# The low half of the convolution's input, computed by VectorE instead of GpSimd

### Which function is being tuned?

```
x = x + conv_block(group_norm(x))          # depthwise 3x3, bn, relu, prune, 1x1, bn, relu, prune
t = tokens(x)                              # each image becomes 784 tokens of 128
t = t + attn(layer_norm(t))                # u >= threshold for q, k, v; causal score > 0.1; mask @ v
t = t + moe(layer_norm(t))                 # top 2 of 8 experts, 128 -> 512 -> gelu -> 128, gated
```

### What does the change do?

The subtraction leaves GpSimd's body. VectorE does it, with the same operands, right after the attention sum of the step, in the midst of the routing; in step 0 it stands between the making of the taps and the block scales. Every signal keeps its meaning: `xlo_ready` still releases the store and the next normalisation. GpSimd's body is left with the row sends.

```diff
--- before.py
+++ after.py
@@ -544,12 +544,6 @@
             table_end = pool.to_reg(2 * TOKENS - 1)
 
             def body(step):
-                if step.image(0):
-
-                    i, _, u = step.image(0)
-                    gate("xhi_ready", i + 1)
-                    G.tensor_tensor(padx[:, 1, 1:1 + SIDE, 1:1 + SIDE], xn64[:, :].rearrange("p (h w) -> p h w", w=SIDE),
-                                    padx[:, 0, 1:1 + SIDE, 1:1 + SIDE], ALU.subtract).then_inc(S["xlo_ready"], 1)
                 if not step.image(4):
                     return
                 i, j, u = step.image(4)
@@ -1252,6 +1246,12 @@
                                 pc[:, :].rearrange("p (h c) -> p h c", h=2)[:, :, 0:HALF].rearrange("p h (q t) -> p t h q", t=NT),
                                 x1[:, u, :].rearrange("p (h q t) -> p t h q", h=2, t=NT), ALU.add).then_inc(S["t2_ready"], 1)
 
+            def low_plane(i):
+
+                dve.wait_ge(S["xhi_ready"], i + 1)
+                V.tensor_tensor(padx[:, 1, 1:1 + SIDE, 1:1 + SIDE], xn64[:, :].rearrange("p (h w) -> p h w", w=SIDE),
+                                padx[:, 0, 1:1 + SIDE, 1:1 + SIDE], ALU.subtract).then_inc(S["xlo_ready"], 1)
+
             def rt3(k):
                 return rt[:, k, :].rearrange("p (t e) -> p t e", e=E)
 
@@ -1266,7 +1266,7 @@
             def take_logits(i, pair):
                 V.tensor_copy(rt[:, 10, :], pair[0:TT, LOGITS:LOGITS + NT * E]).then_inc(S["logit_read"], 1)
 
-            def route(i, j, u, following, att):
+            def route(i, j, u, following, att, norm):
                 link = Chain("dve_z", DVE_STEPS["z"] * i)
 
                 dve.wait_ge(S["logit_read"], i + 1)
@@ -1276,6 +1276,8 @@
                 link(V.scalar_tensor_tensor(out=rt[:, 5, :], in0=rt[:, 4, :], scalar=-3.0e38, in1=rt[:, 0, :], op0=ALU.mult, op1=ALU.add), 6, following)
                 if att:
                     add_attention(*att)
+                if norm:
+                    low_plane(norm[0])
                 pick(link, 5, 2, 6, (None,) * 5, None)
                 V.tensor_tensor(chosen[:, 0:NT * E], rt[:, 4, :], rt[:, 6, :], ALU.add).then_inc(S["chosen_ready"], 1)
 
@@ -1342,16 +1344,19 @@
                 if isinstance(step.k, int) and step.k == 0:
                     block_variances()
                     make_taps()
+                    low_plane(0)
                     block_scales()
                 if att:
                     hide_later(att[0])
                 if moe:
-                    z_link = route(*moe, following, att)
+                    z_link = route(*moe, following, att, norm)
                 else:
                     for part in range(SUM_PARTS):
                         group_sums(part, following)
                     if att:
                         add_attention(*att)
+                    if norm and step.k > 0:
+                        low_plane(norm[0])
                 if cnv:
                     mask_weights(cnv[0])
                 if add:
@@ -1517,7 +1522,7 @@
                         norm_link.n = DVE_STEPS["norm"] - 4
                         scales(norm_link, step, pa)
                     if t == at + 4:
-                        z_link = route(i, i // 2, i % 2, None, None)
+                        z_link = route(i, i // 2, i % 2, None, None, None)
                     if t == at + 9:
                         place(z_link, i, i % 2, pa)
                         low_rows(i, i % 2)
```

### What did one profiled run look like?

The page is one execution under the profiler, slowest core; times in us unless marked ns, Lnnn a source line. Parts: engine busy times, 40 slices in busy tenths (PEclk is TensorE's granted clock), DMA queues, the critical chain, the costliest instruction groups (busy, mean ns, idle before and its releaser), DMA issues.

```text
span 784.8 us, 20796 instructions
## 1 busy us (share of the span) xinstructions
PE 644.6 (82%) x6748; PEld 509.0 (65%) x6748; DVE 581.7 (74%) x1756; ACT 495.3 (63%) x955; POOL 482.1 (61%) x488
## 2 busy tenths in 40 slices
PE   1577778788788888788879898997899999999644
PEld 1244545555554555455548898986899999999533
DVE  6556688799998899798865867883666666666668
ACT  1265367477776777577747878764777777777100
POOL 5000035756776777667765677777777777777750
PEclk9977798889998999799869999999899999999755
DMA  5652467355555555445225344545454565456998
GB/s 144 201 165 82 128 168 148 87 157 169 170 146 159 163 164 154 123 135 152 87 77 109 83 85 80 93 90 117 100 108 100 96 97 100 91 95 156 295 356 310
DMA packets 137297, 108.71 MB, mean 139 GB/s; under 512 B 98451, under 2 KB 119447, under 8 KB 137202
## 3 DMA queue, kind: packets, MB, share of 16 engines
q1 hardware_dynamic: 119570, 75.00, 38.6%
q0 software_dynamic: 13888, 26.03, 12.7%
q10 hardware_dynamic: 3744, 6.43, 2.3%
HBM read 45.26 MB, written 42.85 MB: 112 GB/s over the span
## 4 chain that ended last, share of the span: by engine, by line
PE 35%; DVE 26%; POOL 14%; issue 9%; DMA 8%; ACT 6%; SPq 1%; DVEq 0%; POOLq 0%; ACTq 0%
PE pair_d L843 12%; POOL dispatched_rows L567 7%; POOL expert_rows L577 6%; PE pair_c L826 5%; PE pair_b L826 5%; PE pair_a L641 3%; DMA out<-seen_g 2%; DMA conv_y<-conv_planes 2%; DVE st L1183 2%; DMA conv_planes<-conv_y 2%; DVE xb_x L1484 2%; ACT p_area L934 2%; DVE p_area L1307 2%; DMA expert_rows<-conv_y,dest 1%; DVE p_area L1251 1%
## 5 line engine op out<-in xcount | busy, mean ns | idle before, releaser
L567 POOL DMA_INDIRECT dispatched_rows<-p_area,pos x224 | 219.0, 978 | 113.8 <-issue 73.6
L577 POOL DMA_INDIRECT expert_rows<-conv_y,dest x210 | 226.9, 1081 | 75.7 <-issue 59.7
L843 PE MATMUL pair_d<-w,xb_x 128*128 x2520 | 170.6, 221 | 0.1
L1035 ACT ACTIVATE xb_x<-seen_g 128x512 f16<-128x512 f32 x210 | 121.0, 626 | 58.9 <-PE pair_d L843 58.0
L843 PEld LDWEIGHTS pair_d<-w,xb_x 128*128 128x128 f16 x2520 | 154.2, 99 | 2.8 <-issue 0.2
L1484 DVE TENSOR_TENSOR xb_x<-seen_g,xb_x 128x512 f16<-128x512 f32 x210 | 135.5, 686 | 18.7 <-ACT xb_x L1035 18.3
L1500 DVE TENSOR_TENSOR conv_y<-pair_d,share 128x256 f32<-128x256 f32 x105 | 44.4, 423 | 67.8 <-PE pair_d L843 66.6
L641 PE MATMUL pair_a<-conv_y,p_area 128*32 128x392 f16 x1152 | 67.1, 376 | 18.9 <-DMA conv_y<-conv_planes 12.8
L826 PE MATMUL pair_b<-xrt,w 128*128 128x256 f16 x636 | 79.3, 275 | 0.8 <-DMA xrt<-dispatched_rows 0.8
L551 POOL TENSOR_TENSOR conv_y<-conv_y 128x784 f16<-128x784 f32 x16 | 26.3, 1643 | 86.9 <-ACT conv_y L913 86.8
L826 PE MATMUL pair_c<-xrt,w 128*128 128x256 f16 x624 | 79.2, 278 | 0.2 <-DMA xrt<-dispatched_rows 0.2
(11 more groups left out here) (235 smaller groups left out, 1134.7 us busy)
## 6 DMA issues: line engine op xcount, KB each, us to landing
conv_y<-conv_planes SPq DMA_DIRECT2D x64, 225.0 KB, 3.8
xb_x<-in_x SPq DMA_DIRECT2D x32, 392.0 KB, 4.9
p_area<-expert_rows SPq DMA_DIRECT2D x12, 784.0 KB, 15.6
conv_planes<-conv_y SPq DMA_DIRECT2D x32, 225.0 KB, 2.8
t_all<-p_area SPq DMA_DIRECT2D x16, 392.0 KB, 3.3
out<-seen_g ACTq DMA_DIRECT2D x16, 392.0 KB, 7.1
t_all<-in_L_ffn_W SPq DMA_DIRECT2D x16, 256.0 KB, 5.0
dispatched_rows<-p_area,pos POOLq DMA_INDIRECT x224
```

Source lines behind the costliest of these rows:

```text
L567: pool.indirect_dma_start(xs, bass.IndirectOffsetOnAxis(ap=pos[:, u, t, k:k + 1].bitcast(U32), axis=0), rows[:, u, t, :].bitcast(U32), Non ...
L577: pool.indirect_dma_start(ys, bass.IndirectOffsetOnAxis(ap=dest[:, place, slot, s:s + 1].bitcast(U32), axis=0), y[:, t % STORE_DEEP, s, :] ...
L843: last = T.matmul(dst, ghl[:, t % 2, gp, f * TILE + s * P:f * TILE + (s + 1) * P], w2[:, wp, bass.ds(w0 + f * P, P)], start=False, stop=(f ...
L1035: A.activation(ghl[:, t % 2, 0, h * 2 * TILE:(h + 1) * 2 * TILE], half_of(g, t, h), ACT.Copy).then_inc(S["g_hi_ready"], 1)
```

### How fast was the old version?

| what | value |
|---|---|
| measured time, median of 3 | 785.62 us (784.27 to 787.09) |
| the profiled execution: its own time, its span | 786.69 us, 784.8 us |
| busy share PE, DVE, ACT, POOL | 82%, 74%, 63%, 61% |
| busy in 200 to 250 us: PE, DVE, ACT, POOL | 39.8, 45.9, 37.7, 36.6 of 50 us |
| busy in 600 to 650 us: PE, DVE, ACT, POOL | 49.8, 32.4, 38.3, 39.0 of 50 us |
| the subtraction L551 on POOL, x16 | 1.62 to 1.77 us each, from 12.3 to 359.5 us |
| high plane L913 on ACT in the steps of 199 and 220 us | 200.23 to 201.09, 220.98 to 221.84 us |
| TensorE waits before the convolution L641 for the planes' DMA | 12.8 us, 6 times |
| starts of the attention sum L1251 on DVE, us | 155.8, 178.9, 199.5, 220.2, 243.0, 265.6, 285.7, 306.4, 331.7, 351.8, 372.2 |

### What happened to the run time?

New time over old: 0.9929, so faster.

Over 30 runs each, the kernel took 779.1 us (770.27 to 783.63) after the change and 785.57 us (774.37 to 788.98) before it: a ratio of 0.9929, with a 95% interval of 0.9903 to 0.9955. It is faster by 0.7%, about half of the 12 us that were forecast. The profiled execution took 782.53 us with a span of 780.5 us, which is 3.4 us above the median, so its steps lose somewhat more than those of a typical execution.

What follows compares the result with a forecast made beforehand. VectorE was taken to bound the image pipeline, up to about 410 us. Its bound step falls from 20.75 to about 19.7 us; nine steps go from 21.5 to 20.2 us each, 12 us off: 773.5 us, range 766 to 783.

Steps and rivals of the forecast that it cites:

- the 12 us that were forecast: Image pipeline, nine steps from 179 to 372 us: from 21.5 us each to about 20.2, 12 us off.
- VectorE no longer stands still beside GpSimd's subtraction: Image pipeline: GpSimd's 1.6 us subtraction stretches VectorE's low-row subtraction from 1.08 to 3.15 us, about 2.0 us lost.
- The price of the new pass: One added VectorE pass over 784 columns per image: 0.95 us, with a near-zero wait for the high plane.
- the strongest way to the other side: Row sends, not the subtraction, hold VectorE up: added passes about 3 us, some ten steps 1 to 2 us longer, about 792 us.
- The undisturbed step: Image pipeline: a VectorE-bound step, from one attention sum to the next, goes from 20.75 to about 19.7 us.
- The step that failed: Nine steps from 179 to 372 us: about 20.2 us each expected, against 19.7 us for a VectorE-bound step.
- The mean step: Nine steps from 179 to 372 us: mean falls from 21.5 to about 20.2 us.
- the 12.8 us of waits it named: TensorE's convolution waits for late low planes, 12.8 us in all; not all turn into time, as steps meet VectorE again.

### Why the prediction had the right sign and twice the size

**What made it faster: VectorE no longer stands still beside GpSimd's subtraction.** This is the main cause, and it was forecast. Before, in the nine steps from 179 to 372 us, each subtraction of 1.6 us on GpSimd held one VectorE operation up: the low rows took 3.15 us instead of 1.08, the masking of the weights 2.15 instead of 0.29. The loss was 1.15 to 2.07 us, 1.84 us on the mean; the new pass costs 0.97 us. The difference of 0.87 us is just what the steps at TensorE's full clock gained (20.46 to 19.59 us on the mean), about 7.8 us in nine steps. With the change made, and a subtraction of the same size put back on GpSimd for scratch data alone, the kernel took 794.0 us instead of 779.1 us: 15 us for sixteen subtractions whose results nobody reads. This run gives GpSimd its former load back too, so by itself it does not tell the standstill from a busier GpSimd; the timelines do, for in them VectorE operations of 0.2 to 0.3 us last 0.9 to 2.2 us and end with the subtraction. With the low plane's store moved to the front as well, it was 794.0 against 771.3 us. The Trainium skill, page "SBUF — State Buffer", section "Who interferes with whom", says that VectorE and GpSimd share a pair of ports that one instruction holds to its end, and that a VectorE instruction with two SBUF inputs contends with a GpSimd instruction that reads SBUF. By that rule, the traces agree: a product of two SBUF tiles over 56 columns, otherwise 0.20 us, took 1.35 us, while a sum over as many columns with one input in PSUM ran beside the same subtraction in 0.20 us. The masking has one SBUF tile and a column of factors as its inputs; which rule holds it up was not tested.

**The price of the new pass was right.** It was put at 0.95 us for each image, with almost no wait; it took 0.97 us, and one of sixteen waited, 2.9 us in the third step. Nine of the sixteen passes had row sends of GpSimd beside them, and they took 0.96 to 0.98 us like the others, so the strongest way to the other side (that the sends and not the subtraction hold VectorE up, 792 us) did not come about.

**The undisturbed step was right.** Steps that only VectorE limits were put at about 19.7 us instead of 20.75; the trace has five steps of 19.1 to 19.8 us, mean 19.6. The 20.75 us came from one step; the mean of its kind was 20.5 us before, so the gain was 0.9 us and not 1.05.

**The step that failed: what the steps lose beyond VectorE's own work.** The mean step was put at 20.2 us, which is 19.7 us and only 0.5 us for everything else. It was 21.0 us, 189.0 us for nine steps where 182 us had been expected: the addition was 1.4 us a step, 12.6 us in all. It had been 1.0 us before the change (9.2 us in all, in three steps at 0.80 to 0.93), so it grew where it was to shrink. The five steps in which TensorE's granted clock was 1.00 have the mean of 19.6 us; the 12.6 us lies in the other four, of 21.4 to 24.0 us, in which the clock was 0.86 to 0.92. The prediction had no term for the clock. It reckoned with convolution waits alone, and there too it was wrong in two ways. Of the 12.8 us of waits it named, only 5.9 us lay in the nine steps. And those did not shrink: they were 7.2 us after the change.

The waits stayed for this reason. In the step that begins at 197 us, the low plane was ready 6.3 us earlier, but SyncE issued its store right behind the loads of the high plane, an image load and another store, and the loads that depend on it left 6.3 us after the store instead of 2.5 us. From the attention sum to these loads it was 11.5 us before and 11.3 us after. The prediction had looked at when the data was ready and not at what already stood in the queue at that moment. TensorE also came to the convolution sooner, 14.3 us after the start of the attention sum instead of 15.3 us, so nearly the same arrival made it wait.

Two runs bear on it. With VectorE's subtraction moved back by about 6 us, to about the moment when GpSimd had done it, the kernel took 779.5 us, the same as with the change, and the loads left 11.4 us after the attention sum: the early moment was worth nothing that could be measured. With the store of the low plane issued ahead of those transfers, no wait for planes was left in the nine steps, one of them had a lower clock instead of four, the other eight took 19.5 to 20.0 us, and the kernel took 771.3 us, a ratio of 0.980, which is the size that was forecast for the change (773.5 us). The Trainium skill, page "DMA: Bandwidth & Descriptors", section "Queues, rings and completion order", says that each DMA engine takes the descriptors of a ring in their order. By that rule a store issued last of five is taken up last, and the issue times fit: in the nine steps its dependent loads left 5.1 to 7.5 us after it, against 2.4 to 4.1 us before the change. The run moved the store ahead of all of them at once, so which of the transfers cost most was not measured.

**What stays open.** What lowers the clock is not known. In the change's profile the four steps at a lower clock are the four with waits for planes (2.6, 1.3, 1.1 and 2.25 us). But with the subtraction late the clock stayed at 1.00 through nine waits of 1.3 to 2.5 us, and with the store first it was 0.85 in one step without a wait. So a wait alone does not decide it. Over the 32 recorded executions of the change, time and mean clock go together: the two of 770.3 and 771.6 us had 0.920 and 0.921 over the whole kernel, the eight above 782 us had 0.907 to 0.911. In the run with the late subtraction 15.3 us of waits at full clock came with a mean step of 20.4 us, 0.8 us over the change's undisturbed steps. As an estimate from this, the 7.2 us of waits in the change's profile cost about 3.5 us by themselves, and the larger part of the 12.6 us, about 9 us, was clock; a clean split was not measured.

### What carries over to other kernels?

A GpSimd operation on SBUF can hold VectorE up for about its own length even where the two share no data, so moving it to a saturated VectorE can pay: here a pass of 0.97 us took away 1.84 us of standstill a step, on the mean of nine steps. How much it holds up depends on which VectorE operation it meets; over all sixteen images it was 21.9 us of standstill against 15.5 us of new passes. Making a transfer's data ready earlier is worth only what the queue lets through: look at which transfers are issued ahead of it at the new moment, and move its issue together with the data. And before counting on a wait to go, see in which stretch of the kernel it lies, and whether the long steps have a wait or a lower clock in common.

### What was not expected of the hardware?

The standstill does not depend on the size of VectorE's operation. A product of 56 columns that takes 0.20 us took 1.35 us and 1.92 us, and the masking of 128 columns took 2.10 to 2.35 us, when it began during GpSimd's subtraction or up to 0.6 us before its recorded start; reductions, and operations with an input in PSUM, went through beside it. GpSimd's own subtraction kept its 1.6 to 1.8 us in the kernel before. It can lose as well: in each kernel with the idle subtraction, VectorE's pass of 784 columns twice began 0.15 us ahead of it and kept its 0.98 us, and GpSimd's subtraction took 2.36 instead of 1.68 us. And a store of the same 225 KB took 2.5 us at the median when the low plane's store was issued by itself, and 5.1 us when it was issued behind others, which took back about half of the 5.5 us by which its data was ready earlier.
